# A third PSUM bank for the spread dt in a selective scan, and two softplus steps moved from VectorE to GpSimd

## The chip, the cores and the metric

The kernel runs on the 8 cores of one Trainium2 chip. Each pair of cores holds one batch row of 1024 tokens; both cores of a pair compute the scan over all tokens, and each then computes the rest for its half. There is no traffic between cores. The time is the device time of the slowest core in us. The kernel before takes 1067.68 us (median of 3 runs, 1066.74 to 1090.06).

A core has TensorE (PE in the rows, PEld its weight loads), VectorE (DVE), ScalarE (ACT), GpSimd (POOL) and the DMA queue of SyncE (SP). They run side by side and meet at semaphores; each does its own instructions in the order in which they were written.

## The reference

Input x is (4, 1024, 512). Two blocks are added to it, each behind a layer norm. The first is a Mamba block with an MLP behind it, the second attention with 16 heads. The change lies in the Mamba block's scan:

```python
z, x, Bc, Cc, dt_raw = split(u @ in_proj_w.T, [512, 128, 128, 512, 128])
dt = softplus(dt_raw @ dt_proj_w.T + dt_proj_b)          # (b, l, 512)
A = -exp(A_log)                                          # 512 channels x 32 states
for each token:                                          # h is channels x states
    h = exp(dt * A) * h + (dt * x) * B
    y = (h * C) summed over the 32 states
y = (y + x * D) * silu(z);  out = y @ out_proj_w.T
```

and then `h + silu(xn @ gate_w.T) * (xn @ up_w.T) @ down_w.T`. All is float32.

## The kernel before

`stage12` holds the projections and the scan. The 1024 tokens are two halves t = 0, 1 of 512. In each half the 512 x 32 pairs of channel and state are 128 tiles of 128 partitions x 512 tokens, numbered i (w = 128 t + i over both), 32 to each of the 8 iterations `it`. A tile passes five steps, one engine each:

- TensorE spreads dt over the partitions by a matmul with a 0/1 matrix into a bank of `dt_ps` (`spread_dt`, L881, matmul L885), and dt\*x into a bank of `dtx_ps` (`spread_dtx`, L887, matmul L899). Both have two banks.
- ScalarE turns the spread dt into exp(A dt), in the same PSUM bank (L580).
- VectorE multiplies the spread dtx by B into `dtxB` (`spread_b`, L700). In the second half ScalarE and GpSimd do it for one tile in four (`pooled`; L589, L401); the dtx matmul of such a tile is issued three tiles early.
- VectorE scans along the 512 tokens (`scan`, L717), from the bank of dt and `dtxB` into one of eight places of `h`.
- GpSimd multiplies h by C (L430), and TensorE sums four tiles at a time over the states (`sum_group`, L907), at steps w = 1 modulo 4.

Every engine has a loop `for w in range(256)` and does in step w its part of the scan, and then at most a few operations of other work, whose steps are constants at the head of `stage12`. VectorE does in step w `spread_b(w)` and then `scan(w - 1)`. TensorE does in step w dt of w, dtx of w + 1, perhaps a group sum, and then the other work. The dt matmul of w waits until scan w - 2 has read its bank: `scanned` at least w - 1.

The other work in the first half:

- Products of the input projection (`product`, L855), one chunk of three matmuls a step, in steps 1 to 35 (the rest of t = 0) and 44 to 103 (t = 1), into the two banks of `o_ps`. ScalarE takes each result out (`bring`, L460) in the step after its last chunk.
- Softplus for four blocks of each half, of which the first runs ahead of the loop and seven in it. With after = steps since the block's product: ScalarE writes mag = |a| and pos = max(a, 0) (1) and exp(-mag) into mag (2), VectorE w = 1 + mag into `one_e` (3), ScalarE ln w into `log_w` (4), VectorE in `soft_error` (L680) a guard that zeroes the logarithm where w is 1 (L683) and the error (w - 1) - mag into `one_e` (L684) (5), ScalarE 1/w = exp(-log_w) into `inv_w` (L495) (6), VectorE error / w (L224, `split_softplus` step 0) (7), and GpSimd three more operations at 7, 8, 9 (L226, L228, L231). ScalarE and VectorE split both results into heads and tails (`part_heads`, `part_tails`, L688 and L689) at 14 and 15, and SP stores them to memory, from where `load` brings them back in the layout of the tiles. The semaphore `soft` counts 12 for each block.
- The turns of x for t = 1 at steps 36, 38, 40, 42 (`turn`, L845, to `head_u`, L451, and `tail_u`, L664), through bank 0 of `uy_ps`, whose bank 1 is `y_ps`, where the group sums go.
- ScalarE copies the last column of each four tiles to `carry` (L595) at steps 1 modulo 4.

The other work in the second half (`first_half` on each engine): out_proj's weights from step 4, silu(z) at step 17 (ScalarE L513, which waits for z from memory), the out projection at 28 to 43, the second norm, four groups of transposes back at `BACK_AT` (L935, through o_ps and bank 0 of uy_ps, taken out by L535 and L770), and from step 64 eight sets of gate and up products of 8 steps each. In each set ScalarE computes a silu (L550), and for it loads a function table and then exp's table again; GpSimd makes two weight tails (L442).

Of the kernel before, what the change touches and what calls it, by code (L numbers as in the profile page):

```python
# [8 lines left out]
ALU = mybir.AluOpType  # L9
# [3 lines left out]
P = 128  # L13
# [9 lines left out]
TT = 512  # L23
# [17 lines left out]
def stage12(nc, d, persist):  # L41
# [40 lines left out]
    SOFT_EXP, SOFT_ONE, SOFT_LN, SOFT_ERROR, SOFT_INV, SOFT_SPLIT, SOFT_HEADS, SOFT_TAILS = 2, 3, 4, 5, 6, 7, 14, 15  # L82
# [4 lines left out]
    BACK_AT = (57, 58, 59, 61)  # L87
# [6 lines left out]
    NORM_STEPS, SOFT_STEPS = 15, 12  # L94
# [20 lines left out]
    with ExitStack() as ctx:  # L115
# [100 lines left out]
        def decay(w):  # L216
            return dt_ps[:, w % 2]

        def split_softplus(ops, eng, t, m, step):

            base = SOFT_STEPS * (NC * t + m)
            eng.wait_ge(soft, base + 6 + step)
            if step == 0:
                ops.tensor_tensor(inv_w, inv_w, one_e, ALU.mult).then_inc(soft, 1)  # L224
            elif step == 1:
                ops.tensor_tensor(log_w, log_w, inv_w, ALU.subtract).then_inc(soft, 1)  # L226
            elif step == 2:
                ops.tensor_tensor(log_w, log_w, pos, ALU.add).then_inc(soft, 1)  # L228
            else:
                eng.wait_ge(x_repeated[m % 2], 64 * ((NC * t + m) // 2 + 1))  # L230
                ops.tensor_tensor(inv_w, log_w, x_rep[:, m % 2, :], ALU.mult).then_inc(soft, 1)  # L231

        with nc.Block() as block:
# [161 lines left out]
            def _(pool):  # L395
# [23 lines left out]
                for w in range(UP * HALF_TILES):  # L419
# [26 lines left out]
            def _(act):  # L446
# [4 lines left out]
                def head_u(t, s):  # L451
# [5 lines left out]
                    nc.scalar.activation(u_head[:, :, P * s:P * (s + 1)], u_bank(t, s).rearrange("p (c t) -> p c t", c=NC),  # L457
# [31 lines left out]
                def soft_ln(t, m):  # L489
                    act.wait_ge(soft, SOFT_STEPS * (NC * t + m) + 2)  # L490
                    nc.scalar.activation(log_w, one_e, ACT.Ln).then_inc(soft, 1)

                def soft_inv(t, m):
                    act.wait_ge(soft, SOFT_STEPS * (NC * t + m) + 5)
                    nc.scalar.activation(inv_w, log_w, ACT.Exp, scale=-1.0).then_inc(soft, 1)  # L495

                def part_heads(t, m):
                    n = NC * t + m
                    act.wait_ge(soft, SOFT_STEPS * n + 10)
# [77 lines left out]
                for w in range(UP * HALF_TILES):  # L577
                    t, i = divmod(w, HALF_TILES)
                    act.wait_ge(dt_ready, w + 1)
                    nc.scalar.activation(decay(w), dt_ps[:, w % 2], ACT.Exp, scale=negA[:, i:i + 1]).then_inc(exp_done, 1)  # L580
# [16 lines left out]
                    if t == 0:  # L597
                        if i in (NORM_AT + 6, NORM_AT + 9):
                            root(1, (i - NORM_AT - 6) // 3)
                        s, j = divmod(i - TURN_AT, TURN_STEP)  # L600
                        if j == 0 and 0 <= s < NS:
                            head_u(1, s)
                        for half, name in AT:
                            if i == AT[half, name] + 1:
# [1663 lines left out]
```

## Time and profile before

| | |
|---|---|
| median of 3 runs | 1067.68 us |
| the profiled execution | 1071.33 us, span 1069.6 us on its slowest core |
| the other cores' spans | 1052.8 to 1065.9 us |
| busy: PE, DVE, ACT, POOL | 806.4, 768.6, 462.6, 603.2 us |
| scans, first and last start | 68.1 and 626.2 us |
| one scan; one dtx\*B | 1.21 (t = 0) and 1.27 us (t = 1); 0.67 us |
| exp of a tile; multiply by C | 0.66; 1.33 us |

All rows are of the slowest core. A row of windows gives start and end of a stretch in us from the span's start, its length, the busy us (and the number of instructions begun) of PE, PEld, DVE, ACT and POOL, the mean granted TensorE clock as a share of 2.4 GHz, the DMA engines' busy share and GB/s. A row of groups gives line, engine, operation, what it writes <- reads and the shapes, the count, then busy us and mean ns of one, then the engine's idle us before them and what ended it. A row of the timeline gives start and length in us, and in brackets the idle time ahead with what ended it; "issue" means that the profile shows no releaser. Busy time includes what an instruction stands for its data or its port once it has begun.

### The profile page before, as it was taken

Reading aid. Unit: us, or ns where it says so; the run is one execution under the profiler, and the core shown is the slowest. Engines: PE = TensorE matmul, PEld = TensorE weight load, DVE = VectorE, ACT = ScalarE, POOL = GpSimd, SP = SyncE. Lnnn points to the kernel's source line nnn. Section 1 sums busy time; section 2 is a strip of 40 time slices with the busy share of each in tenths; the row PEclk is TensorE's granted clock in tenths of the full one; section 3 lists DMA queues with packets and bytes.
Section 4 is the critical chain, followed back from the end, with each engine's and each line's share of the span. In section 5 each row is a group of like instructions: output and inputs, shape, how many; then the busy total and the mean of one; then the engine's idle time right before and its main releaser. Section 6 shows DMA issues by size and latency. Waiting matters only on the chain. (4 is left out here: it accounts for less than half of the span.)

```text
span 1069.6 us, 10408 instructions; the slowest of 8 cores (1052.8 to 1069.6 us)
## 1 busy us (share of the span) xinstructions
PE 806.4 (75%) x3420; PEld 484.2 (45%) x3420; DVE 768.6 (72%) x937; ACT 462.6 (43%) x742; POOL 603.2 (56%) x413
## 2 busy tenths in 40 slices
PE   1548757778866776877888847979789994399698
PEld 1424334334422223433444425867668783255355
DVE  5259999999999979988889846174655513466854
ACT  4334754554643453466565634233234210134252
POOL 3027567667767767788898945232322754044553
PEclk9868987868956656968899977999999997679699
DMA  6351633254172361410510028332331336917001
GB/s 169 118 109 49 159 83 82 82 111 111 53 148 80 63 163 39 99 50 24 144 40 30 1 70 291 93 89 89 118 112 46 131 135 179 217 37 189 21 1 40
DMA packets 75269, 103.34 MB, mean 97 GB/s; under 512 B 7376, under 2 KB 34256, under 8 KB 75216
## 3 DMA queue, kind: packets, MB, share of 16 engines
q1 hardware_dynamic: 75216, 102.68, 36.3%
q8 instruction: 27, 0.44, 0.2%
q14 instruction: 26, 0.21, 0.1%
HBM read 72.18 MB, written 28.31 MB: 94 GB/s over the span
## 5 line engine op out<-in xcount | busy, mean ns | idle before, releaser
L430 POOL TENSOR_TENSOR s_hc<-s_h,s_C_in 128x512 f32<-128x512 f32 x256 | 336.3, 1331 | 169.2 <-DVE s_h L717 88.8
L580 ACT ACTIVATE s_dt_ps<-s_dt_ps,s_negA 128x512 f32<-128x512 f32 x256 | 168.4, 662 | 267.6 <-PE s_dt_ps L885 267.2
L885 PE MATMUL s_dt_ps<-s_dt_in,s_spread 128*128 128x512 f32 x256 | 141.6, 557 | 115.0 <-DVE s_h L717 113.7
L717 DVE TENSOR_TENSOR_SCAN s_h<-s_dt_ps,s_carry,s_dtxB 128x512 f32<-128x512 f32 x128 | 161.8, 1271 | 28.0 <-issue 27.9
L700 DVE TENSOR_TENSOR s_dtxB<-s_dtx_ps,s_B_in 128x512 f32<-128x512 f32 x224 | 149.8, 669 | 29.6 <-PE s_dtx_ps L899 29.0
L885 PEld LDWEIGHTS s_dt_ps<-s_dt_in,s_spread 128*128 128x128 f32 x256 | 57.0, 223 | 220.9 <-DVE s_h L717 198.4
L717 DVE TENSOR_TENSOR_SCAN s_h<-s_dt_ps,s_dtxB 128x512 f32<-128x512 f32 x128 | 154.6, 1208 | 0.2 <-DVE s_dtxB L700 0.2
L899 PE MATMUL s_dtx_ps<-s_dtx_in,s_spread 128*128 128x512 f32 x256 | 119.3, 487 | 36.6 <-DMA s_B_in<-B_s 24.1
L1283 POOL TENSOR_TENSOR s_w_tail<-s_raw,s_w_head 128x1536 fp32r<-128x1536 f32 (+1 forms) x20 | 58.9, 2952 | 126.6 <-ACT s_w_head L1172 108.4
L907 PE MATMUL s_uy_ps<-s_hc,s_gather 128*32 128x512 f32 x512 | 92.1, 800 | 3.3 <-POOL s_hc L430 3.3
L1930 POOL TENSOR_TENSOR s_row_sum<-s_row_sum,s_prob 128x1536 f32<-128x1536 f32 (+1 forms) x12 | 46.4, 3870 | 79.1 <-PE s_y_ps L2101 66.8
L899 PEld LDWEIGHTS s_dtx_ps<-s_dtx_in,s_spread 128*128 128x128 f32 x256 | 59.6, 233 | 53.3 <-issue 24.5
L1985 DVE TENSOR_REDUCE s_mx<-s_s_ps 128x1 f32<-128x512 f32 (+1 forms) x80 | 45.5, 595 | 30.9 <-PE s_s_ps L2065 25.0
L36 PE MATMUL s_o_ps<-x_head,in_w_head 128*128 128x512 f32 x136 | 61.8, 454 | 4.8 <-DVE s_dt_w_tail L792 3.8
L37 PE MATMUL s_o_ps<-x_tail,in_w_head 128*128 128x512 f32 x136 | 56.9, 418 | 0.0
L401 POOL TENSOR_TENSOR s_dtxB<-s_x_repeated,s_B_in 128x512 f32<-128x512 f32 x32 | 41.5, 1296 | 27.3 <-PE s_uy_ps L907 19.3
L36 PE MATMUL s_gu_ps<-x_head,s_w_head 128*128 128x512 f32 x112 | 46.7, 417 | 13.2 <-ACT s_gate_up_squares L1249 9.0
L2085 PE MATMUL s_e_ps<-s_q_stack,s_k_stack 98*128 98x512 f32 (+3 forms) x128 | 46.6, 427 | 12.8 <-DMA s_q_stack<-s_nm_t 12.8
L38 PE MATMUL s_o_ps<-x_head,in_w_tail 128*128 128x512 f32 x136 | 55.7, 410 | 0.0
L2062 PE MATMUL s_s_ps<-s_k_stack,s_q_stack 96*128 96x512 f32 (+1 forms) x80 | 40.0, 534 | 16.6 <-DMA s_k_stack<-k_s 13.6
L36 PE MATMUL s_acc_ps<-s_w_head,in_w_head 128*128 128x512 f32 x88 | 36.6, 416 | 14.5 <-POOL s_w_tail L1283 13.8
L36 PEld LDWEIGHTS s_o_ps<-x_head,in_w_head 128*128 128x128 f32 x136 | 27.9, 205 | 41.7 <-issue 30.8
(328 smaller groups left out, 1590.6 us busy)
## 6 DMA issues: line engine op xcount, KB each, us to landing
s_C_in<-C_s SPq DMA_DIRECT2D x32, 256.0 KB, 7.1
s_k_stack<-k_s SPq DMA_DIRECT2D x9, 512.0 KB, 14.8
dt_s<-s_parts SPq DMA_DIRECT2D x32, 128.0 KB, 2.4
dtx_s<-s_parts SPq DMA_DIRECT2D x32, 128.0 KB, 2.5
s_dt_in<-dt_s SPq DMA_DIRECT2D x8, 512.0 KB, 6.1
s_dtx_in<-dtx_s SPq DMA_DIRECT2D x8, 512.0 KB, 7.0
k_s<-s_k_out SPq DMA_DIRECT2D x8, 512.0 KB, 2.8
s_raw<-down_w SPq DMA_DIRECT2D x15, 256.0 KB, 4.5
```

Of the source, the lines that this page charges most:

```text
L36: nc.tensor.matmul(out, w_head, x_head, start=first, stop=False)
L37: nc.tensor.matmul(out, w_head, x_tail, start=False, stop=False)
L38: return nc.tensor.matmul(out, w_tail, x_head, start=False, stop=last)
L430: nc.gpsimd.tensor_tensor(hc[:, w % 8], h[:, w % 8], C_in[:, it % 2, v % 4], ALU.mult).then_inc(multiplied, 1)
L580: nc.scalar.activation(decay(w), dt_ps[:, w % 2], ACT.Exp, scale=negA[:, i:i + 1]).then_inc(exp_done, 1)
L700: nc.vector.tensor_tensor(dtxB[:, w % BRING], dtx_ps[:, POSITION[w] % 2], B_in[:, it % 2], ALU.mult).then_inc(b_done, 1)
L717: nc.vector.tensor_tensor_scan(h[:, w % 8], decay(w), dtxB[:, w % BRING], start, ALU.mult, ALU.add).then_inc(scanned, 1)
L885: nc.tensor.matmul(dt_ps[:, w % 2], spread[:, sel], dt_in[:, u, half, :], start=True, stop=True).then_inc(dt_ready, 1)
L899: nc.tensor.matmul(dtx_ps[:, n % 2], spread[:, sel], dtx_in[:, u, half, :], start=True, stop=True).then_inc(dtx_ready, 1)
L907: last = nc.tensor.matmul(y_ps[STATE * r:STATE * (r + 1), :], gather[:, q], hc[:, (GROUP * g + r) % 8], start=q == 0, stop=q == TILES // G ...
L1283: nc.gpsimd.tensor_tensor(tail, source, head.bitcast(F32), ALU.subtract).then_inc(w_ready, 1)
L2085: nc.tensor.matmul(e_ps[:, hh, cols], k_st[0:QK + 2, it, hh, P * blk:P * (blk + 1)], q_st[0:QK + 2, it, hh, first_query(blk):OWN], start=T ...
```

## The change

- `dt_ps` gets a third bank, taken from `uy_ps`, of which only `y_ps` is left. Tile w uses bank w modulo 3; the dt matmul of w waits for scan w - 3. It is issued a step earlier: step w issues dtx of w + 1 first and then dt of w + 1.
- The turns and the transposes back use the two banks of `o_ps`. The turn s = 0 and 1 of t = 1 wait until ScalarE has emptied the banks; on ScalarE, `bring` comes ahead of `head_u` within a step. `BACK_AT` is (57, 58, 60, 62), and the third and fourth group wait for the tails of the first and second.
- Softplus has 13 counts. After Ln, ScalarE also copies w - 1 into `inv_w` (a copy with bias -1). VectorE keeps the guard alone (`soft_guard`). GpSimd makes the error, `inv_w` - mag into mag, at step 5, and its product with 1/w, now in `one_e`, at step 7; its other three operations move to 8, 9, 10. Ahead of the loop VectorE does these itself, as before.

```diff
-    SOFT_EXP, SOFT_ONE, SOFT_LN, SOFT_ERROR, SOFT_INV, SOFT_SPLIT, SOFT_HEADS, SOFT_TAILS = 2, 3, 4, 5, 6, 7, 14, 15
+    SOFT_EXP, SOFT_ONE, SOFT_LN, SOFT_GUARD, SOFT_ERROR, SOFT_INV, SOFT_SPLIT, SOFT_HEADS, SOFT_TAILS = 2, 3, 4, 5, 5, 6, 7, 14, 15
...
-    BACK_AT = (57, 58, 59, 61)
+    BACK_AT = (57, 58, 60, 62)
...
-        uy_ps = ps("uy_ps", [P, 2, TT])
-        y_ps = uy_ps[:, 1, :]
+        y_ps = ps("y_ps", [P, TT])[:, :]
         o_ps = ps("o_ps", [P, 2, TT])
-        dt_ps = ps("dt_ps", [P, 2, TT])
+        dt_ps = ps("dt_ps", [P, 3, TT])
...
-        back_bank = lambda c: o_ps[:, c % 3, :] if c % 3 < 2 else uy_ps[:, 0, :]
-        u_bank = lambda t, s: uy_ps[:, 0 if t else s % 2, :]
+        back_bank = lambda c: o_ps[:, c % 2, :]
+        u_bank = lambda s: o_ps[:, s % 2, :]
...
         def decay(w):
-            return dt_ps[:, w % 2]
+            return dt_ps[:, w % 3]
...
-            eng.wait_ge(soft, base + 6 + step)
+            eng.wait_ge(soft, base + 7 + step)
             if step == 0:
-                ops.tensor_tensor(inv_w, inv_w, one_e, ALU.mult).then_inc(soft, 1)
+                ops.tensor_tensor(one_e, one_e, mag, ALU.mult).then_inc(soft, 1)
             elif step == 1:
-                ops.tensor_tensor(log_w, log_w, inv_w, ALU.subtract).then_inc(soft, 1)
+                ops.tensor_tensor(log_w, log_w, one_e, ALU.subtract).then_inc(soft, 1)
...
+        def soft_error(ops, eng, t, m):
+
+            eng.wait_ge(soft, SOFT_STEPS * (NC * t + m) + 5)
+            ops.tensor_tensor(mag, inv_w, mag, ALU.subtract).then_inc(soft, 1)
...
-                            step = i - AT[half, f"dt{m}"] - SOFT_SPLIT + 1
-                            if 1 <= step < 4:
+                            after = i - AT[half, f"dt{m}"]
+                            if after == SOFT_ERROR:
+                                soft_error(nc.gpsimd, pool, half, m)
+                            step = after - SOFT_SPLIT
+                            if 0 <= step < 4:
                                 split_softplus(nc.gpsimd, pool, half, m, step)
...
                     nc.scalar.activation(log_w, one_e, ACT.Ln).then_inc(soft, 1)
+                    nc.scalar.activation(inv_w, one_e, ACT.Copy, bias=-1.0).then_inc(soft, 1)
...
-                    nc.scalar.activation(inv_w, log_w, ACT.Exp, scale=-1.0).then_inc(soft, 1)
+                    nc.scalar.activation(one_e, log_w, ACT.Exp, scale=-1.0).then_inc(soft, 1)
...
-                def soft_error(t, m):
+                def soft_guard(t, m):
                     dve.wait_ge(soft, SOFT_STEPS * (NC * t + m) + 3)
                     nc.vector.scalar_tensor_tensor(log_w, one_e, 1.0, log_w, ALU.is_gt, ALU.mult).then_inc(soft, 1)
-                    nc.vector.scalar_tensor_tensor(one_e, one_e, 1.0, mag, ALU.subtract, ALU.subtract).then_inc(soft, 1)
...
-                            if after == SOFT_SPLIT:
-                                split_softplus(nc.vector, dve, half, m, 0)
...
-                    if t or s >= 2:
-                        pe.wait_ge(u_tail_done, n if t else n - 1)
+                    if s >= 2:
+                        pe.wait_ge(u_tail_done, n - 1)
+                    elif t:
+                        pe.wait_ge(o_free[s], len(range(s, NOUT, 2)))
...
-                    if w >= 2:
-                        pe.wait_ge(scanned, w - 1)
-                    nc.tensor.matmul(dt_ps[:, w % 2], spread[:, sel], dt_in[:, u, half, :], start=True, stop=True).then_inc(dt_ready, 1)
+                    if w >= 3:
+                        pe.wait_ge(scanned, w - 2)
+                    nc.tensor.matmul(decay(w), spread[:, sel], dt_in[:, u, half, :], start=True, stop=True).then_inc(dt_ready, 1)
...
-                        if c >= 3:
-                            pe.wait_ge(u_tail_done, NS * UP + c - 2)
+                        if c >= 2:
+                            pe.wait_ge(u_tail_done, NS * UP + c - 1)
...
                 spread_dtx(0)
+                spread_dt(0)
                 for w in range(UP * HALF_TILES):
                     t, i = divmod(w, HALF_TILES)
-                    spread_dt(w)
                     for v in SPREADS[w]:
                         spread_dtx(v)
+                    if w + 1 < UP * HALF_TILES:
+                        spread_dt(w + 1)
                     if w >= 2 * GROUP and w % GROUP == 1:
                         sum_group(w // GROUP - 2)
```

## Rows read from the trace of the kernel before

**Rows 1.** Windows of the slowest core, columns as explained above

```profile
68.00:354.80 286.80, 213.56 (x751) 108.14 (x750) 277.05 (x328) 149.97 (x251) 193.31 (x149) 0.81 0.38 91
354.80:395.00 40.20, 28.99 (x78) 10.22 (x76) 33.97 (x38) 21.43 (x32) 31.02 (x24) 0.61 0.65 151
395.00:492.00 97.00, 72.54 (x242) 33.56 (x242) 91.21 (x103) 48.50 (x82) 75.34 (x58) 0.76 0.22 57
492.00:628.90 136.90, 113.96 (x453) 59.28 (x454) 118.50 (x130) 84.35 (x124) 121.38 (x96) 0.94 0.16 43
```

**Rows 2.** Groups of 68:354: busy us, mean ns of one, then idle before them

```profile
L717 DVE TENSOR_TENSOR_SCAN s_h<-s_dt_ps,s_dtxB 128x512 f32<-128x512 f32 x128 | 154.6, 1208 | 0.2 <-DVE s_dtxB L700 0.2
L700 DVE TENSOR_TENSOR s_dtxB<-s_dtx_ps,s_B_in 128x512 f32<-128x512 f32 x128 | 85.5, 668 | 9.1 <-PE s_dtx_ps L899 8.8
...
L885 PE MATMUL s_dt_ps<-s_dt_in,s_spread 128*128 128x512 f32 x127 | 71.4, 562 | 72.2 <-DVE s_h L717 71.7
...
L684 DVE SCALAR_TENSOR_TENSOR s_softplus<-s_softplus 128x512 f32<-128x512 f32 x7 | 11.3, 1614 | 0.0
...
L226 POOL TENSOR_TENSOR s_softplus<-s_softplus 128x512 f32<-128x512 f32 x7 | 9.0, 1287 | 0.0
...
L224 DVE TENSOR_TENSOR s_softplus<-s_softplus 128x512 f32<-128x512 f32 x7 | 4.6, 659 | 0.0
```

**Rows 3.** Timeline 311:314: start, us, engine, line, operation [idle before <-releaser]

```profile
311.56 0.66 DVE L683 SCALAR_TENSOR_TENSOR s_softplus<-s_softplus 128x512 f32<-128x512 f32 x1
...
311.71 1.64 POOL L430 TENSOR_TENSOR s_hc<-s_h,s_C_in 128x512 f32<-128x512 f32 x1 [0.43 <-DVE s_h L717]
...
312.14 1.76 DVE L684 SCALAR_TENSOR_TENSOR s_softplus<-s_softplus 128x512 f32<-128x512 f32 x1
```

**Rows 4.** Timeline 186:200, a late TensorE

```profile
189.22 0.63 PE L885 MATMUL s_dt_ps<-s_dt_in,s_spread 128*128 128x512 f32 x1
...
189.65 0.63 PE L899 MATMUL s_dtx_ps<-s_dtx_in,s_spread 128*128 128x512 f32 x1
...
190.21 1.94 PE L907 MATMUL s_uy_ps<-s_hc,s_gather 128*32 128x512 f32 x8
...
193.58 0.39 PE L899 MATMUL s_dtx_ps<-s_dtx_in,s_spread 128*128 128x512 f32 x1
...
194.01 0.69 DVE L700 TENSOR_TENSOR s_dtxB<-s_dtx_ps,s_B_in 128x512 f32<-128x512 f32 x1 [1.87 <-PE s_dtx_ps L899]
```

**Rows 5.** Waits of 354:628: us in total, times, longest

```profile
DVE s_h L717 <- issue: 27.9, 18, 5.0
```

**Rows 6.** Timeline 536:560, one gate-and-up set

```profile
537.52 0.66 ACT L580 ACTIVATE s_dt_ps<-s_dt_ps,s_negA 128x512 f32<-128x512 f32 x1 [1.80 <-PE s_dt_ps L885]
...
538.21 1.28 ACT L550 ACT_TABLE_LOAD   x1
...
539.50 0.60 ACT L550 ACTIVATE s_softplus<-s_o_ps 128x512 f32<-128x512 f32 x1
...
540.12 1.28 ACT L580 ACT_TABLE_LOAD   x1
...
541.41 1.24 ACT L580 ACTIVATE s_dt_ps<-s_dt_ps,s_negA 128x512 f32<-128x512 f32 x2
...
542.16 1.28 DVE L717 TENSOR_TENSOR_SCAN s_h<-s_dt_ps,s_carry,s_dtxB 128x512 f32<-128x512 f32 x1 [1.69 <-issue]
```

**Rows 7.** Timeline of GpSimd, 480:628

```profile
570.89 1.29 POOL L430 TENSOR_TENSOR s_hc<-s_h,s_C_in 128x512 f32<-128x512 f32 x1 [0.75 <-DVE s_h L717]
```

**Rows 8.** Timeline 388:404, the wait for z

```profile
390.27 1.91 ACT L513 ACTIVATE s_x_rows<-s_x_rows 128x2048 f32<-128x2048 f32 x1 [1.70 <-DMA s_x_rows<-z_s]
...
394.24 1.28 DVE L717 TENSOR_TENSOR_SCAN s_h<-s_dt_ps,s_carry,s_dtxB 128x512 f32<-128x512 f32 x1 [4.98 <-issue]
```

**Rows 9.** Timeline of VectorE, 490:560, tile 64 of the second half

```profile
498.84 1.28 DVE L717 TENSOR_TENSOR_SCAN s_h<-s_dt_ps,s_carry,s_dtxB 128x512 f32<-128x512 f32 x1 [1.89 <-issue]
```

**Rows 10.** Timeline of ScalarE, 36:48, the first softplus

```profile
39.95 1.28 ACT L495 ACT_TABLE_LOAD   x1
```

More of the change, by code:

```diff
@@ L92, in stage12 @@
     SET_STEPS = 4
-    NORM_STEPS, SOFT_STEPS = 15, 12
+    NORM_STEPS, SOFT_STEPS = 15, 13
     bank = lambda t, name: (NOUT * t + OUTS.index(name)) % 2
@@ L456, in head_u @@
                         act.wait_ge(out_ready, NOUT * t)
-                    nc.scalar.activation(u_head[:, :, P * s:P * (s + 1)], u_bank(t, s).rearrange("p (c t) -> p c t", c=NC),
+                    nc.scalar.activation(u_head[:, :, P * s:P * (s + 1)], u_bank(s).rearrange("p (c t) -> p c t", c=NC),
                                          ACT.Copy).then_inc(u_head_done, 1)
@@ L579, in _ @@
                     act.wait_ge(dt_ready, w + 1)
-                    nc.scalar.activation(decay(w), dt_ps[:, w % 2], ACT.Exp, scale=negA[:, i:i + 1]).then_inc(exp_done, 1)
+                    nc.scalar.activation(decay(w), decay(w), ACT.Exp, scale=negA[:, i:i + 1]).then_inc(exp_done, 1)
                     for v in SPREADS[w]:
@@ L599, in _ @@
                             root(1, (i - NORM_AT - 6) // 3)
+                        for half, name in AT:
+                            if i == AT[half, name] + 1:
+                                bring(half, name)
                         s, j = divmod(i - TURN_AT, TURN_STEP)
@@ L602, in _ @@
                             head_u(1, s)
-                        for half, name in AT:
-                            if i == AT[half, name] + 1:
-                                bring(half, name)
                         for half, m in SOFTS:
@@ L666, in tail_u @@
                     dve.wait_ge(u_head_done, NS * t + s + 1)
-                    nc.vector.tensor_tensor(u_tail[:, :, cols], u_bank(t, s).rearrange("p (c t) -> p c t", c=NC),
+                    nc.vector.tensor_tensor(u_tail[:, :, cols], u_bank(s).rearrange("p (c t) -> p c t", c=NC),
                                             u_head[:, :, cols].bitcast(F32), ALU.subtract).then_inc(u_tail_done, 1)
@@ L796, in _ @@
                 soft_one(0, 0)
-                soft_error(0, 0)
+                soft_guard(0, 0)
+                soft_error(nc.vector, dve, 0, 0)
                 for step in range(4):
@@ L829, in _ @@
                                 soft_one(half, m)
-                            if after == SOFT_ERROR:
-                                soft_error(half, m)
-                            if after == SOFT_SPLIT:
-                                split_softplus(nc.vector, dve, half, m, 0)
+                            if after == SOFT_GUARD:
+                                soft_guard(half, m)
                             if after == SOFT_TAILS:
@@ L847, in turn @@
                     pe.wait_ge(normed, NORM_STEPS * t + 12 + s)
-                    if t or s >= 2:
-                        pe.wait_ge(u_tail_done, n if t else n - 1)
+                    if s >= 2:
+                        pe.wait_ge(u_tail_done, n - 1)
+                    elif t:
+                        pe.wait_ge(o_free[s], len(range(s, NOUT, 2)))
                     for c in range(NC):
-                        last = nc.tensor.transpose(u_bank(t, s)[:, P * c:P * (c + 1)], xb[:, s, P * c:P * (c + 1)], ident[:, :])
+                        last = nc.tensor.transpose(u_bank(s)[:, P * c:P * (c + 1)], xb[:, s, P * c:P * (c + 1)], ident[:, :])
                     last.then_inc(turned, 1)
```

4 lines of the change are left out of this document (2 added, 2 removed).

## The prediction

> **What bounds the kernel now.** I read the cores first: the slowest spans 1069.6 us, the others 1052.8 to 1065.9, so this is one ordinary execution. Everything the diff touches lies in the scan stage, so next the windows [rows 1]. In the first half of the sequence (68 to 354.8) VectorE is busy 277 of 286.8 us: it is the bound, with 9.8 us idle. In the second half the picture changes in three steps: 6.2 us idle of 40.2, 5.8 of 97, and 18.4 of 136.9, and in the last GpSimd is busy 121.4 us, more than VectorE's 118.5. So there are two stages with two limits, and each part of the change has to be read against its own.
>
> Then the groups of the first half [rows 2]. Per tile VectorE makes dtx\*B (0.67 us) and a scan (1.21 us). What it makes beside them is the softplus work, and two groups of seven stand out: the error term takes 1.61 us each, the product with 1/w 0.66. The timeline says why [rows 3]: guard and error are the same kind of instruction on the same size, the guard starts at 311.56 and takes 0.66, GpSimd's multiply starts at 311.71, and the error term behind it takes 1.76. VectorE stood some 1.1 us for GpSimd there. The idle 9 us of VectorE are waits for the dtx matmul. The late case [rows 4]: TensorE makes dt, dtx, the group sum (1.94 us at the lower of its two clock levels, 1.2 GHz), a product, dt again and then the dtx that VectorE has stood 1.87 us for.
>
> In the second half 27.9 us of VectorE's idle time stand ahead of the scan, 18 times [rows 5]. The view names no releaser, so I looked at the timeline [rows 6]: between one decay exp (537.52) and the next (541.41) ScalarE loads silu's table, runs silu and loads exp's table again, 3.2 us; the scan starts as soon as the exp behind it ends, after 1.69 us idle. In the same sets GpSimd stands only some 0.75 us [rows 7].
>
> **The change, part by part.**
> *Softplus work leaves VectorE.* Seven error terms and seven products leave the loop: 7 x (1.61 + 0.66) = 15.9 us. Durations in the timeline overlap the next instruction by 0.08 us (311.56 + 0.66 is past 312.14 [rows 3]), 14 times, so 14.8 us. All of it is on the bound engine: -14.8.
>
> *GpSimd takes them up:* 14 operations of 1.29 us as its others of that shape [rows 2], 18 us in a half in which it is busy 193 of 287 [rows 1]. Per softplus that is five operations in tiles 5, 7, 8, 9, 10 on top of the multiply; GpSimd falls behind the scans by about half a tile each time, the ring of h has eight slots, and there are 17 tiles until the next softplus. Cost nothing, as long as scans are not held for `multiplied`; if this cover were gone the cost would be at most 18 us. VectorE makes such an operation in 0.66 us alone [rows 2, 3]. The Trainium skill (GPSIMD Engine Reference, 4.1 Engine selection) speaks against the move: elementwise work belongs on VectorE, two-input operations being about twice as slow on GpSimd. The trace agrees in the ratio, 1.29 to 0.66; by that rule alone the move would lose 14 x 0.63 = 8.8 us, but it counts engine time and not which engine is the bound.
>
> *ScalarE gets a copy with bias -1* behind each Ln. The trace has none; the nearest are its copies, exps and silus of this size, 0.59 to 0.66 us [rows 6]. In the loop it lies in ScalarE's idle half (150 busy of 287 [rows 1]): nothing. In the first softplus, ahead of the loop, it delays the exp table load at 39.95 [rows 10], and then 1/w and all behind it; what is won there (the error beside 1/w) was hidden under this load already. +0.5, bounds 0 and 0.7.
>
> *The third bank, first half.* The dt matmul of w+1 is issued in step w behind the dtx matmul and waits for scan w-2, the same scan that dt of w waited for. So TensorE gets nothing earlier, but it is one dt and one dtx ahead when the scan releases it. In the late case [rows 4] two matmuls at 0.43 us spacing drop out between release and the late dtx: 0.86 of the 1.87 us. Bounds for the 8.8 us of such waits [rows 2]: all gone, or none, and beyond that more of them, as VectorE now arrives sooner. TensorE stood 72 us for scans in this half, which speaks for few new ones. I take -4.5 and +2 for new ones: -2.5. ScalarE's carry copy (steps 1 modulo 4) now has to wait for scan w-2, with the next exp behind it; that exp needs the same scan through its matmul, so nothing.
>
> *The third bank, second half.* With its exp a tile (1.8 us) ahead, ScalarE's 3.2 us of silu no longer end behind the scan: each stall of about 1.7 us could go. What comes next is GpSimd. In 492 to 628.9 the idle 18.4 of VectorE cannot all go, since GpSimd has 15.5 idle. The sets repeat every 16.3 us with 0.75 us of GpSimd idle [rows 7], some eight of them: 6 us, and 2.5 us from the looser first sets: -8.5, bounds 4 and 15.5. In 395 to 492 GpSimd has 21.7 idle and VectorE 5.8: -4.5. In 354.8 to 395 I take nothing: there ScalarE waits 1.70 us for z from memory, and silu of four blocks (1.91) and two tables stand between the arrival and the next exp [rows 8]. The load hangs on a store of y some 25 us earlier, in the same loop, so arriving at it a tile sooner makes the wait longer and the scan at 394.24 no earlier; its 4.98 us remain.
>
> *The two shared banks.* Transposes use the output banks. The last block of the way back moves a tile (61 to 62), so the first gate product at tile 64 waits for a VectorE operation one tile later, with the dtx matmul queued behind. The stall of 1.89 us two tiles on [rows 9] absorbs it; I leave that stall in. The single turn at tile 36 waits for dt3's two copies; TensorE has three tiles of work ahead for VectorE there. Nothing, at worst 2 us each. No DMA is moved and no queue of SP changes its order.
>
> *Sum:* -14.8 - 2.5 - 4.5 - 8.5 + 0.5 = -29.8. The profiled execution took 1071.3 us (span 1069.6 and 1.7 around it), 3.6 more than the median of 1067.7. 1071.3 - 29.8 = 1041.5, and against the median **1038**.
>
> **Rivals.**
> *TensorE becomes the bound of the first half* (chance 0.12). If it ran at the lower level throughout, 256 spreads, 79 products of three (steps 1 to 35 and 44 to 103, less the gaps that softplus leaves) and 30 group sums cost 256 x 0.43 + 237 x 0.43 + 30 x 1.94 = 270 us, more than the 269.5 I leave, and with the tiles without a product, where it waits for scans, about what it is now. Then only the second half gains: 1067.7 - 13 = 1055. Against it: the mean granted clock is 0.81 there [rows 1], and in the late case the clock rose (0.39 at 193.58 against 0.63 before) just after TensorE had worked without a break.
>
> *The port is paid elsewhere* (0.12). Guards and the parts' tails still read two SBUF operands on VectorE, 21 of them, and GpSimd is now busier around them. Each can stand 1.1 us (1.76 less 0.66 [rows 3]): 23 us at most, half of it likely in this case, 1050. The guard in rows 3 came first and GpSimd waited (1.64 for 1.29), which speaks against. The Trainium skill (SBUF — State Buffer, "SBUF: two separate sides") has it that whichever of the two starts first holds the pair for its whole instruction.
>
> *The lead is no lead* (0.06): the matmul still waits for the same scan, and what is freed is lost where stage 3 starts. About 1063.
>
> *Slower* (0.07). A bring of step w+1 on ScalarE used to find its product done, because dt of w+1 was queued behind it. Now exp w+1 runs first and ScalarE stands for the product: up to a group sum (1.94), three matmuls (1.3) and the copy (0.6), 3.8 us ahead of exp w+2, against 5.3 us of three tiles of VectorE. The slack of 1.5 us decides: where a table load of 1.28 or a full bank adds more, every bring stalls the scan. 25 brings in the first half x 1.5 us = 37: 1038 + 37 = 1075. Against it: ScalarE is busy half the time, and no scan of the first half waits today (0.2 us [rows 2]).
>
> **How the numbers follow.** The forecast has 0.63. Its own range is 1026 (all 8.8 of dtx waits and 12 us of the sets gone) to 1047. The first two rivals reach 1056, so the range is 1026 to 1056; outside lie the last two rivals and some of the tails. About 2% (21 us, 1046) is what a measurement of this kernel tells from no change. Faster: 0.58 of the forecast, some of the port case, 0.65. Same: 0.30. Slower by over 2%: 0.05.
>
> **What would show it.** The first half takes 268 to 271 us instead of 286.8, VectorE's groups of 1.61 and 0.66 us are gone and guards stay near 0.7. The idle time ahead of the scan falls from 27.9 to about 14, of which some 5 at the wait for z. Sets come every 15.6 us with GpSimd hardly idle. I am wrong if waits for dtx grow past 15 us, if guards or tails stretch, or if ScalarE waits for products ahead of its brings.

## The result, and the profile after

The changed kernel takes 1051.83 us (median of 5 runs, 1048.28 to 1057.58); on the same chip the kernel before took 1069.13 (1066.74 to 1090.06, 5 runs). The ratio is 0.9847, 95% interval 0.9802 to 0.9893. Run twice more on the chip, the change gave 0.9802 (0.9752 to 0.9853) and 0.9835 (0.9799 to 0.9871). No interval reaches 1, so it is faster, by some 16 to 21 us (1.5 to 2.0%). That is less than the 2% from which on the prediction spoke of "faster" (chance 0.65); by its own measure this is "same" (0.30). The forecast was 29.8 us.

In the profiled execution of after, the cores of one die had a lower granted clock, so I compare core 7, on the other die, with core 7 of before (the core of all rows above), and for the stages I take medians over the eight cores. First the four windows of [rows 1] in the kernel after, cut at the same tiles:

```profile
67.10:337.90 270.80, 216.99 (x752) 110.16 (x750) 267.56 (x315) 154.06 (x259) 207.93 (x163) 0.81 0.41 97
337.90:377.00 39.10, 23.45 (x78) 8.83 (x76) 33.02 (x37) 20.29 (x31) 30.74 (x24) 0.72 0.66 155
377.00:470.00 93.00, 66.66 (x242) 31.91 (x242) 92.02 (x104) 50.14 (x84) 75.04 (x58) 0.79 0.23 60
470.00:601.50 131.50, 106.70 (x451) 62.48 (x451) 122.12 (x129) 85.00 (x123) 121.05 (x96) 0.92 0.17 44
```

The second number is the length: 16.0, 1.1, 4.0 and 5.4 us less than in [rows 1]. The fifth pair is VectorE. In the first half it made 13 instructions fewer and was busy only 9.5 us less, where 15.9 us of instructions were taken from it. In the last window it was busy 3.6 us **more** (122.12 against 118.50) for one instruction fewer. Something else on VectorE has grown. The groups of its operations on two SBUF operands show it, first of before, then of after (whole execution, core 7; busy us, mean ns of one, idle before):

```profile
L780 DVE TENSOR_TENSOR in_w_tail<-s_softplus,in_w_head 128x512 fp32r<-128x512 f32 x8 | 8.2, 1024 | 1.2 <-ACT in_w_head L554 1.2
L688 DVE TENSOR_TENSOR s_parts<-s_softplus,s_parts 128x512 fp32r<-128x512 f32 x8 | 8.6, 1070 | 1.2 <-ACT s_parts L503 1.2
```

```profile
L707 DVE TENSOR_TENSOR s_dtxB<-s_dtx_ps,s_B_in 128x512 f32<-128x512 f32 x224 | 149.4, 667 | 24.5 <-PE s_dtx_ps L906 24.1
L695 DVE TENSOR_TENSOR s_parts<-s_softplus,s_parts 128x512 fp32r<-128x512 f32 x8 | 19.2, 2395 | 1.2 <-ACT s_parts L511 1.2
L787 DVE TENSOR_TENSOR in_w_tail<-s_softplus,in_w_head 128x512 fp32r<-128x512 f32 x8 | 12.8, 1602 | 0.7 <-ACT in_w_head L562 0.7
L696 DVE TENSOR_TENSOR s_parts<-s_softplus,s_parts 128x512 fp32r<-128x512 f32 x8 | 6.5, 812 | 0.0
L691 DVE SCALAR_TENSOR_TENSOR s_softplus<-s_softplus 128x512 f32<-128x512 f32 x8 | 5.5, 683 | 1.5 <-ACT s_softplus L498 1.5
```

The first tail of a part (L688, now L695) went from 1.07 to 2.40 us each and the tail in the gate and up sets (L780, now L787) from 1.02 to 1.60. The second part's tail (L689 before, 9.7 us) fell to 6.5, and the guard (L683 before, 0.78 us; now L691) to 0.68. dtx\*B, with one operand in PSUM, is where it was: 0.667 against 0.668 in [rows 2].

The timeline of one first tail in the kernel after (start, length, engine; GpSimd, the two tails of VectorE, and ScalarE's two copies that they wait for):

```profile
206.27 1.26 POOL L434 TENSOR_TENSOR s_hc<-s_h,s_C_in 128x512 f32<-128x512 f32 x1
...
207.50 1.25 POOL L230 TENSOR_TENSOR s_softplus<-s_softplus,s_x_repeated 128x512 f32<-128x512 f32 x1
...
208.72 4.95 POOL L434 TENSOR_TENSOR s_hc<-s_h,s_C_in 128x512 f32<-128x512 f32 x4
208.79 0.63 ACT L510 ACTIVATE s_parts<-s_softplus 128x512 fp32r<-128x512 f32 x1 [1.91 <-POOL s_softplus L230]
...
209.32 0.61 ACT L511 ACTIVATE s_parts<-s_softplus 128x512 fp32r<-128x512 f32 x1
...
210.54 3.68 DVE L695 TENSOR_TENSOR s_parts<-s_softplus,s_parts 128x512 fp32r<-128x512 f32 x1
...
214.15 0.68 DVE L696 TENSOR_TENSOR s_parts<-s_softplus,s_parts 128x512 fp32r<-128x512 f32 x1
```

GpSimd works off its backlog without a gap: its four multiplies by C run from 208.72 to 213.67. The tail begins at 210.54, with the copies it waits for done at 209.93, and ends at 214.22, 0.55 us after the string's end. The one behind it, with GpSimd out of work, takes 0.68. The same line took 4.00 us at 246.25 and 3.87 at 315.58.

Ahead of the scan, idle time did what was forecast. In the second half (354 to 628 in [rows 5]) the waits ahead of the scan fell from 27.9 us to this:

```profile
DVE s_h L724 <- issue: 12.1, 9, 6.2
DVE s_dtxB L707 <- PE s_dtx_ps L906: 3.3, 3, 2.2
```

The longest is still the wait for z, the 4.98 of [rows 8], now 6.16:

```profile
377.07 1.28 DVE L724 TENSOR_TENSOR_SCAN s_h<-s_dt_ps,s_carry,s_dtxB 128x512 f32<-128x512 f32 x1 [6.16 <-issue]
```

### The profile page after: what moved, and what is told of

The parts are those of the page before. It is cut to its first block and busy times, and to the rows that moved or that the text cites. A ratio compares the mean times of both kernels' runs of the same rounds, so it can differ in the third digit from the quotient of the medians.

```text
span 1049.8 us, 10416 instructions; the slowest of 8 cores (1021.7 to 1049.8 us)
## 1 busy us (share of the span) xinstructions
PE 803.6 (77%) x3420; PEld 498.9 (48%) x3420; DVE 763.5 (73%) x923; ACT 468.5 (45%) x750; POOL 615.7 (59%) x427
## 5 line engine op out<-in xcount | busy, mean ns | idle before, releaser
L892 PE MATMUL s_dt_ps<-s_dt_in,s_spread 128*128 128x512 f32 x256 | 129.1, 504 | 35.5 <-DVE s_h L724 34.9
L906 PEld LDWEIGHTS s_dtx_ps<-s_dtx_in,s_spread 128*128 128x128 f32 x256 | 55.2, 216 | 156.9 <-DVE s_dtxB L707 116.6
L914 PE MATMUL s_y_ps<-s_hc,s_gather 128*32 128x512 f32 x512 | 87.6, 764 | 2.9 <-POOL s_hc L434 2.9
L1994 DVE TENSOR_REDUCE s_mx<-s_s_ps 128x1 f32<-128x512 f32 (+1 forms) x80 | 45.6, 595 | 33.6 <-PE s_s_ps L2074 27.5
L2094 PE MATMUL s_e_ps<-s_q_stack,s_k_stack 98*128 98x512 f32 (+3 forms) x128 | 47.6, 435 | 10.2 <-DMA s_q_stack<-s_nm_t 10.2
L36 PE MATMUL s_gu_ps<-x_head,s_w_head 128*128 128x512 f32 x112 | 50.4, 450 | 6.4 <-ACT s_gate_up_squares L1258 4.6
L2071 PE MATMUL s_s_ps<-s_k_stack,s_q_stack 96*128 96x512 f32 (+1 forms) x80 | 41.6, 556 | 15.8 <-DMA s_k_stack<-k_s 13.2
L405 POOL TENSOR_TENSOR s_dtxB<-s_x_repeated,s_B_in 128x512 f32<-128x512 f32 x32 | 41.4, 1295 | 18.5 <-PE s_y_ps L914 13.8
L37 PE MATMUL s_gu_ps<-x_tail,s_w_head 128*128 128x512 f32 x112 | 49.5, 442 | 0.0
L38 PE MATMUL s_gu_ps<-x_head,s_w_tail 128*128 128x512 f32 x112 | 49.3, 440 | 0.0
```

The costliest lines, as they stand in the source:

```text
L36: nc.tensor.matmul(out, w_head, x_head, start=first, stop=False)
L37: nc.tensor.matmul(out, w_head, x_tail, start=False, stop=False)
L38: return nc.tensor.matmul(out, w_tail, x_head, start=False, stop=last)
L892: nc.tensor.matmul(decay(w), spread[:, sel], dt_in[:, u, half, :], start=True, stop=True).then_inc(dt_ready, 1)
L906: nc.tensor.matmul(dtx_ps[:, n % 2], spread[:, sel], dtx_in[:, u, half, :], start=True, stop=True).then_inc(dtx_ready, 1)
L914: last = nc.tensor.matmul(y_ps[STATE * r:STATE * (r + 1), :], gather[:, q], hc[:, (GROUP * g + r) % 8], start=q == 0, stop=q == TILES // G ...
```

## The experiments

The theory after the first result: both parts work, and each gives back about half, because VectorE's operations on two SBUF operands stand for GpSimd, which is busier (softplus) or was expected to have less slack (the sets). Rivals were that the two parts disturb each other, that the gate and up sets are held by TensorE's order or by ScalarE's table loads, and that the third bank alone, not GpSimd, stretches what is behind it. The edits are to the kernel after unless said otherwise.

This table is computed from the traces: medians over the eight cores in us, for the first half's scans, the second half's, VectorE's idle time in each, the seven first and seven second part tails in the loop, and the seven of the eight gate and up tails that start ahead of the last scan (in "first half" and "second half" a scan's start is the cut).

| run | first half | second half | idle 1 | idle 2 | tail 1 | tail 2 | gate-up tail | median us |
|---|---|---|---|---|---|---|---|---|
| before | 284.5 | 269.6 | 9.1 | 28.5 | 7.2 | 10.1 | 7.5 | 1069.13 |
| after | 268.0 | 261.6 | 1.5 | 14.2 | 16.9 | 6.9 | 14.7 | 1051.83 |
| e0_after | 267.3 | 262.4 | 1.6 | 15.2 | 15.0 | 8.0 | 14.7 | 1048.3 |
| e10_after_again | 266.9 | 262.6 | 1.6 | 14.0 | 14.4 | 8.0 | 15.3 | 1047.65 |
| e1_bank_alone | 276.9 | 261.9 | 3.0 | 14.9 | 6.8 | 9.1 | 14.7 | 1056.68 |
| e2_softplus_alone | 277.1 | 269.6 | 10.7 | 28.5 | 14.0 | 8.0 | 7.2 | 1063.12 |
| e3_order | 272.4 | 260.9 | 6.6 | 11.6 | 14.3 | 8.0 | 15.8 | 1047.49 |
| e4_tails16 | 265.4 | 262.6 | 1.2 | 14.4 | 13.8 | 7.5 | 14.9 | 1043.23 |
| e5_memset | 251.4 | 250.0 | 1.5 | 14.6 | none | none | none | 1023.62 |
| e6_pool_less | 268.1 | 252.5 | 1.5 | 8.1 | 16.8 | 6.9 | 8.3 | 1049.75 |
| e7_error_only | 278.8 | 262.0 | 7.8 | 14.4 | 7.5 | 10.1 | 14.4 | 1056.94 |
| e8_less_tails16 | 267.6 | 252.6 | 2.3 | 9.1 | 16.8 | 6.3 | 7.6 | 1034.69 |
| e9_less_tails17 | 264.7 | 254.0 | 1.4 | 8.8 | 11.6 | 8.0 | 8.3 | 1033.28 |
| e11_before_less | 284.6 | 268.1 | 9.3 | 22.5 | 6.9 | 10.1 | 6.7 | 1078.35 |

e4, e5, e7 and e8 were timed once, and e11 twice (1068.8 and 1087.9); what these say is read from the stages, not from the time.

**The change again, and each part alone.** e0 is the kernel after, unchanged. e1 has the third bank with the old softplus, e2 the new softplus with two banks:

```diff
# e1, against the kernel after
-                            after = i - AT[half, f"dt{m}"]
-                            if after == SOFT_ERROR:
-                                soft_error(nc.gpsimd, pool, half, m)
-                            step = after - SOFT_SPLIT
-                            if 0 <= step < 4:
+                            step = i - AT[half, f"dt{m}"] - SOFT_SPLIT + 1
+                            if 1 <= step < 4:
...
-                    nc.scalar.activation(inv_w, one_e, ACT.Copy, bias=-1.0).then_inc(soft, 1)
...
+                    nc.vector.scalar_tensor_tensor(one_e, one_e, 1.0, mag, ALU.subtract, ALU.subtract).then_inc(soft, 1)
...
+                            if after == SOFT_SPLIT:
+                                split_softplus(nc.vector, dve, half, m, 0)
# e2, against the kernel before: the same lines the other way round
```

> The changed kernel again, beside its parts and on the same chip. Both theories: as measured before, 14 to 19 us under the kernel before; first half of the scan near 268 us (284.5 before), second half near 262 (269.6), a wait of about 0.7 us of VectorE ahead of the scan in each gate-and-up set.

> Third bank, early dt matmul and shared output banks alone; softplus as before. Theory A (two gains that add, and the port takes part of the second): VectorE's waits for dtx in the first half fall from 9 us to 2 to 3, its part tails stay at 1.0 and 1.3 us; first half 278, second half 261 to 263 as in the changed kernel; 12 to 15 us under the kernel before. Rival B (the first half gained by softplus alone, TensorE's waits are only shifted): first half 283 to 285, and 8 us under the kernel before in all.

> The softplus move alone, two dt banks as before. Theory A: the error (11.3 us) and the product (4.6) leave VectorE, but its first part tail grows from 1.07 to over 2 us as GpSimd comes there with a backlog, so the first half falls by 7 to 9 us only, to 276; second half unchanged at 269 to 271; 6 to 9 us under the kernel before. Rival B: the tails grow because TensorE runs ahead, not because GpSimd has more work; then they stay at 1.1 us here, and the first half falls by 14 to 16 us.

e1 gave 0.988 (0.9831 to 0.9928), e2 0.9939 (0.991 to 0.9969). The parts add: the first half gains 7.6 with the bank, 7.4 with softplus, and 16.5 to 17.6 with both, 1.5 to 2.6 more than the sum; the second gains 7.7 with the bank and nothing with softplus. So they don't disturb each other. In e2 the 14.8 us of work that left VectorE come down to 7.4 by three things that grew in the first half (medians over the eight cores): the two part tails together by 4.6 us, idle time by 1.5, and the norm of the next x (L670 in e2, from 3.4 to 4.5) by 1.1. The table also says which part stretches which tail. The bank alone leaves the parts' tails and stretches the gate and up tail (core 7, whole execution, so the part's eighth tail ahead of the loop is in it):

```profile
L779 DVE TENSOR_TENSOR in_w_tail<-s_softplus,in_w_head 128x512 fp32r<-128x512 f32 x8 | 12.9, 1610 | 0.7 <-ACT in_w_head L553 0.7
...
L687 DVE TENSOR_TENSOR s_parts<-s_softplus,s_parts 128x512 fp32r<-128x512 f32 x8 | 7.5, 932 | 1.2 <-ACT s_parts L502 1.2
```

Softplus alone does the opposite:

```profile
L696 DVE TENSOR_TENSOR s_parts<-s_softplus,s_parts 128x512 fp32r<-128x512 f32 x8 | 14.7, 1834 | 1.2 <-ACT s_parts L512 1.2
...
L788 DVE TENSOR_TENSOR in_w_tail<-s_softplus,in_w_head 128x512 fp32r<-128x512 f32 x8 | 7.4, 923 | 0.9 <-ACT in_w_head L563 0.9
```

**The order of the two matmuls.** In the sets of after some stalls remain. One of them on core 7, with the gate and up tail ahead of it:

```profile
589.86 2.94 POOL L434 TENSOR_TENSOR s_hc<-s_h,s_C_in 128x512 f32<-128x512 f32 x2
589.89 1.78 DVE L787 TENSOR_TENSOR in_w_tail<-s_softplus,in_w_head 128x512 fp32r<-128x512 f32 x1
...
592.33 0.50 PE L906 MATMUL s_dtx_ps<-s_dtx_in,s_spread 128*128 128x512 f32 x1 [2.28 <-DVE s_dtxB L707]
...
592.67 0.39 PE L892 MATMUL s_dt_ps<-s_dt_in,s_spread 128*128 128x512 f32 x1
...
593.10 0.66 ACT L588 ACTIVATE s_dt_ps<-s_dt_ps,s_negA 128x512 f32<-128x512 f32 x1 [3.05 <-PE s_dt_ps L892]
...
593.78 1.28 ACT L558 ACT_TABLE_LOAD   x1
...
597.74 2.46 DVE L724 TENSOR_TENSOR_SCAN s_h<-s_dt_ps,s_carry,s_dtxB 128x512 f32<-128x512 f32 x2 [0.73 <-issue]
```

The dt matmul stood behind a dtx matmul that waited 2.28 us for dtx\*B, and with it ScalarE, whose silu and two tables then ended 0.73 us late. e3 turns the order within the step; a wait for loaded data, which the dtx matmul made for both, now stands ahead of the dt matmul too:

```diff
+                    if w and w % TILES == 0:
+                        pe.wait_ge(loaded[u], 16 * DMAS * (w // TILES // 2 + 1))
...
+                    if w + 1 < UP * HALF_TILES:
+                        spread_dt(w + 1)
                     for v in SPREADS[w]:
                         spread_dtx(v)
-                    if w + 1 < UP * HALF_TILES:
-                        spread_dt(w + 1)
```

> The changed kernel with the dt matmul of w+1 issued ahead of the dtx matmuls of the step. Theory A: in the changed kernel the dt matmul stands behind a dtx matmul that waits for VectorE's dtx*B at steps 0 modulo 4, so the exp has almost no lead where silu follows it; with the order turned the waits of 0.7 to 1.05 us ahead of the scan in the sets vanish and the second half falls by 2 to 5 us, to 258, with GpSimd without idle time in the sets; waits for dtx in the first half grow by 1 to 2 us. Rival B (GpSimd or its port bound the sets): the waits ahead of the scan vanish, but the gate-and-up tails grow by as much, and the second half stays at 261 to 263.

The ratio was 0.9791 (0.9739 to 0.9843), by its interval no different from after. The waits ahead of the scan in the sets went: in the second half of core 7 one is left, that for z.

```profile
DVE s_dtxB L707 <- PE s_dtx_ps L908: 6.0, 6, 2.6
DVE s_h L724 <- issue: 5.0, 1, 5.0
```

The second half gained only 1.5 us of it (258 was expected), and the gate and up tail took 15.8 instead of 14.7. In the first half the turned order cost 5 us, where 1 to 2 were expected: idle time rose from 1.6 to 6.6, waits for the dtx matmul that now runs behind dt. So of the third bank's gain of 7.6 us in the first half most belongs to dtx being issued ahead of dt.

**Without the tails.** e5 leaves the tails out and fills their place with zeros:

```diff
-                    nc.vector.tensor_tensor(parts[:, 1, :].bitcast(F32R), log_w, parts[:, 0, :], ALU.subtract)
-                    nc.vector.tensor_tensor(parts[:, 3, :].bitcast(F32R), inv_w, parts[:, 2, :], ALU.subtract).then_inc(soft, 1)
+                    nc.vector.memset(parts[:, 1, :], 0.0)
+                    nc.vector.memset(parts[:, 3, :], 0.0).then_inc(soft, 1)
...
+                        nc.vector.memset(persist["gu_tail"][:, n, :].bitcast(F32), 0.0).then_inc(hidden, 1)
```

> The changed kernel with VectorE's part tails (16 operations) and gate-and-up tails (8) replaced by a write of zeros of the same size, which reads nothing: the tails of both splits are left out of the computation. Theory A (these stand for the port): no long ones are left, the first half falls by 14 to 18 us, to 250 to 253, of which about 6 are the work itself; in the second half GpSimd binds the sets, so that only 2 to 6 us of the 15 go and VectorE's idle time ahead of the scans grows. Rival B (the long durations are waits that come back elsewhere in any case): the first half falls by the 6 us of work only.

The first half took 251.4 us, 15.9 less than e0, the second 250.0, 12.4 less: 28.3 together. The 21 tails of the table's columns take 37.7 us in e0, and a memset takes 0.485 (10.2 for 21), so 27.5 of it is the tails, us for us on the path. Undisturbed, at 0.66 each, they would be 13.9 (an estimate): some 24 of the 37.7 us is standing for GpSimd, where in the kernel before it was some 11 (24.8 less 13.9). The sets went from 34.0, 33.7, 34.0 us for 16 tiles to 29.8 three times (medians over the eight cores, from tile 72 of the half on), so TensorE, ScalarE and GpSimd can do a set of 8 tiles in 14.9 us; the sets' pace of 17 us is none of theirs. That misses the expectation, in which GpSimd bound the sets and only 2 to 6 us would go: GpSimd costs here by making VectorE's tails long. And GpSimd's string is as long without the tails; here around one softplus (core 7, GpSimd):

```profile
191.09 1.28 POOL L235 TENSOR_TENSOR s_softplus<-s_softplus 128x512 f32<-128x512 f32 x1
192.33 2.52 POOL L434 TENSOR_TENSOR s_hc<-s_h,s_C_in 128x512 f32<-128x512 f32 x2
194.80 1.28 POOL L223 TENSOR_TENSOR s_softplus<-s_softplus 128x512 f32<-128x512 f32 x1
...
202.19 1.27 POOL L230 TENSOR_TENSOR s_softplus<-s_softplus,s_x_repeated 128x512 f32<-128x512 f32 x1
203.42 6.20 POOL L434 TENSOR_TENSOR s_hc<-s_h,s_C_in 128x512 f32<-128x512 f32 x5
209.95 1.29 POOL L434 TENSOR_TENSOR s_hc<-s_h,s_C_in 128x512 f32<-128x512 f32 x1 [0.33 <-DVE s_h L724]
```

From step 5 of softplus GpSimd has no gap for 18.5 us (191.09 to 209.6), in which VectorE begins ten scans, and the multiplies at its end run in the steps where the tails come.

**Less on GpSimd.** e6 gives one of the two dtx\*B that GpSimd makes in a set of eight tiles back to VectorE, 0.67 us a set; ScalarE's copy of 0.60 us for it goes too. e11 does the same to the kernel before. e7 gives softplus's product back to VectorE (step 7) and leaves the error on GpSimd.

```diff
# e6, e11
-    pooled = lambda w: HALF_TILES <= w < TILES_ALL and w % 4 == LEAD
+    pooled = lambda w: HALF_TILES <= w < TILES_ALL and w % (8 if w >= HALF_TILES + SETS_AT else 4) == LEAD
# e7
-                            step = after - SOFT_SPLIT
-                            if 0 <= step < 4:
+                            step = after - SOFT_SPLIT + 1
+                            if 1 <= step < 4:
...
+                            if after == SOFT_SPLIT:
+                                split_softplus(nc.vector, dve, half, m, 0)
```

> The changed kernel with one of the two dtx*B products of each set of 8 tiles given back from GpSimd and ScalarE to VectorE, from tile 64 of the second half on (8 operations in all). Theory A (GpSimd and the port bind the sets): although VectorE has 8 x 0.58 us more to do, the gate-and-up tails shrink from 15 to 9 to 11 us, the waits of 0.7 us ahead of the scan go, and the second half falls by 3 to 7 us, to 256 to 259. Rival B (VectorE's own work or ScalarE's silu bind the sets): the second half grows by up to 4.6 us, to 263 to 267.

> The kernel before (two dt banks, old softplus) with one dtx*B less on GpSimd and ScalarE in each set from tile 64 of the second half on. 16 tiles of sets take 33.8 us in the kernel before, 34.0 in the changed one and 31 with the third bank and one dtx*B less. Theory A (the third bank takes the wait for silu away, but its gain shows only once GpSimd has room): here the wait of 1.7 us stays, filled by 0.6 us of dtx*B at most; 16 tiles take 32.8 to 34, second half 267 to 270. Rival C (the third bank is worth nothing in the sets, the room on GpSimd gives all): 16 tiles take 31 us, second half 260 to 262.

> The changed kernel with the product error times 1/w back on VectorE at step 7; GpSimd makes the error and three more, four operations as against five. Theory A (each operation adds to the string that the part tails then stand for): the first tail falls from 15 to about 11 us, while the product costs VectorE 5 to 10 us, since it now meets a GpSimd that is behind; first half 267 to 271. Rival B (the tails do not hang on GpSimd's count): tails stay at 15 us and the first half rises by 5 us, to 272.

e6: the second half took 252.5 us, 9.9 less than e0, with **more** work on VectorE (256 to 259 was expected), and the gate and up tail is back at 8.3 (here all eight of core 7):

```profile
L787 DVE TENSOR_TENSOR in_w_tail<-s_softplus,in_w_head 128x512 fp32r<-128x512 f32 x8 | 9.0, 1125 | 0.7 <-ACT in_w_head L562 0.7
```

Sixteen tiles of the sets took 31.7, 30.9 and 30.2 us. In e11, with two banks, they took 32.6, 33.8 and 32.6, and the second half gained 1.5 us. So the third bank gains 2 us for 16 tiles where GpSimd has room, and nothing where it has none (34.0 with the bank, 33.8 without). From tile 64 to the last scan the medians are 132.3 us before, 132.8 with the bank (e0), 131.9 with the room alone (e11) and 123.6 with both (e6): neither is a gain by itself, and together they are worth 8.7. ScalarE's copy that went is not what did it, as e5 keeps it and has the sets at 14.9 us; for the same reason TensorE and the tables don't hold the sets of after. The measured time of e6 scattered (1041.2 to 1059.4, ratio 0.9825, 0.973 to 0.9919) and can't be told from that of after.

e7: the first tail fell back to 7.5 us, but now the product stood on VectorE, and ahead of it was a wait for GpSimd's error (core 7, the seven in the loop):

```profile
L223 DVE TENSOR_TENSOR s_softplus<-s_softplus 128x512 f32<-128x512 f32 x7 | 11.1, 1591 | 5.3 <-POOL s_softplus L235 5.3
...
L695 DVE TENSOR_TENSOR s_parts<-s_softplus,s_parts 128x512 fp32r<-128x512 f32 x7 | 7.4, 1059 | 0.0
```

The first half took 278.8 us, 11 more than with both operations on GpSimd. It moved back 4.6 us of work ([rows 2]) and paid 16.4 for it, with 5.4 won back at the two tails (medians). The expectation had 267 to 271 us and a first tail of 11, its rival 272: both missed. The short tail doesn't show alone that one operation less on GpSimd is enough, since VectorE now stands at step 7 while GpSimd catches up.

**The tails later.** If the string ends two tiles behind the tails, tails one or two steps later would miss it:

```diff
-    SOFT_HEADS, SOFT_TAILS = 14, 15
+    SOFT_HEADS, SOFT_TAILS = 15, 16      # e4; e8 is this with e6's edit; e9 has 16, 17 with e6's edit
```

> The changed kernel with heads and part tails a step later (15 and 16 instead of 14 and 15). Theory A (VectorE stands at the part tails until GpSimd has worked off the string that the five softplus operations left): with one more tile to catch up, the first tail falls from 15 us for eight to 9 to 12, and the first half of the scan by 3 to 6 us, to 262 to 264. Rival B (the tails only meet GpSimd at random, backlog or not): they stay at 15 and 8 us and the first half at 267 to 268.

> The same with heads and part tails one step later (15 and 16). Theory A: between the two, first half 264 to 266, second half 252 to 254. Rival B: as at 14 and 15.

> The changed kernel with one dtx*B less on GpSimd per set (as in the experiment before) and with heads and part tails two steps later (16 and 17). Theory A (without the tails in its way GpSimd needs some 18.5 us from step 5 to work off its string, ten and a half tiles, that is until step 15 or 16): at step 17 it has caught up, the first tail falls from 15 us for eight to 6 to 8, the first half to 260 to 262, the second half stays at 252 to 254; 8 to 14 us under the changed kernel. Rival B (the tails meet GpSimd wherever they stand): first half 265 to 268. What could spoil it: ScalarE's bring of the next block waits for the tails one step before it.

> The changed kernel beside these, on the same chip: 17 to 21 us under the kernel before, first half 267 to 268, second half 261 to 263.

One step later brought 1.9 us in the first half of e4, and cost 0.5 in that of e8 (267.6 against 267.1, the mean of e0 and e10), with tail 1 at 13.8 and 16.8: a miss, hardly more than two executions differ. Two steps later (e9) tail 1 fell to 11.6 and the first half to 264.7, 2.2 less than e10 on the same chip. That is a miss too: the theory had 6 to 8 and 260 to 262, its rival ("the tails meet GpSimd wherever they stand") 265 to 268. So the tails stand for GpSimd, but no step was found that is clear of its string, and why is not shown. e9 is the fastest kernel that computes all: 1033.28 us (6 runs, 1024.7 to 1037.6), ratio 0.9671 (0.963 to 0.9712), beside 0.9835 for the kernel after on the same chip. By the stages most of that is e6's edit (8.6 us of the second half against 2.2 of the first).

## Why the prediction was right, and where it was not

The time lies in the range and the direction was right, the forecast of 1038 is some 10 to 14 us too low. The median cores' change of the first half is -16.5 (forecast -17.3) and of the second -8.0 (forecast -13.0). The agreement in the first half is luck: softplus brought too little and the bank too much. Of the rest, the start of the scans stayed (65.7 to 66.0), and what follows them took 438 to 442 us against 437.6; why is not known.

- **Softplus leaves VectorE, -14.8: half of it came.** The instructions left as forecast (15.9 us busy). What failed is "GpSimd takes them up ... Cost nothing": the only cost that I let in was a scan held for `multiplied`, and none was. Most of the cost came by the tails: 17.3 us for both before, 22.4 to 23.8 in three executions after, 5.1 to 6.5 us more. Without the third bank this part gave 7.4 us. The rival of the port described it, with the wrong place: the guards took 0.68 each, less than the 0.78 before, and the tails, which I priced at 1.1 us of waiting at most, waited up to 3.3 each.
- **The rule of the Trainium skill (GPSIMD Engine Reference, 4.1 Engine selection)** that elementwise work belongs on VectorE would by itself have made the move a loss of 8.8; it gained 7.4 alone. The engine that bounds the half counted for more than the engine time, and still half the gain was lost by way of the slower engine.
- **Third bank, first half, -2.5: mis-sized, -7.6.** Idle time on VectorE fell from 9.1 to 1.5 us, and to 3.0 in e1. I had granted half of the 8.8 us of dtx waits and added 2 for new ones. e3 shows what I sized too small: that dtx now stands ahead of dt in the queue is worth about 5 us by itself.
- **Third bank, 395 to 492, -4.5: right**, -4.0 on core 7. **354.8 to 395, nothing: nearly right**, -1.1, the wait for z stayed as reasoned. Cut by tiles over all eight cores, though, the 64 tiles ahead of the sets, which end a few tiles behind these two windows, went from 137.4 to 128.5 us: all of the second half's gain lies there.
- **Sets, -8.5: the step that failed.** On core 7 the last window is 5.4 us shorter, but the comparison of like with like over 48 tiles of the sets gives 33.8, 33.3, 33.9 before and 34.0, 33.7, 34.0 after (e0): nothing. A stall of 1.69 us fell to 0.73 ([rows 6] and 597.74 above), and on core 7 the idle time ahead of the scan fell from 27.9 to 12.1 us, as I wrote that it would ("to about 14"). From tile 64 to the last scan VectorE's idle time fell from 17.2 to 9.1 us, and 7.2 us came back in the gate and up tails. I had the limit, GpSimd's 0.75 us idle a set [rows 7], but took a full GpSimd to be a bound on the pace alone, and not a price on VectorE before that bound is reached.
- **The shared banks, nothing: right within about 1 us.** Around tile 64 (60 to 70) VectorE's waits were 2.7 us before and 3.3 (after) to 3.8 (e0); the stall of [rows 9] absorbed most.
- **ScalarE's copy, +0.5:** not to be told from nothing. **TensorE as the bound** did not happen: the granted clock was 0.81 as before and VectorE is busy 267.56 of 270.80 us. **Slower** did not happen, but its mechanism did: in the first half ScalarE stood for products 15 times, 16.6 us in all and 2.9 at most, where it was 1.5 us before (e1 18.7, e2 0.4: it comes with the third bank). It cost next to nothing, since VectorE stands idle only 1.5 us in that half. The sign that I had named for it, ScalarE waiting for products ahead of its brings, was thus there without the loss.

The shares are shown by e1 and e2; that GpSimd's load is what takes the gain of the sets is shown by e5, e6 and e11; that the string of GpSimd stretches the first tail is shown by its timeline, by e2 and e5, and by where the long tails end (last section), with e4, e8 and e9 as misses on where a tail would be clear of it.

## What to carry to other kernels

Work that is moved off the bounding VectorE onto GpSimd is not free while GpSimd has idle time on average: look for VectorE's operations with two SBUF operands that come within the backlog, and price each at up to the backlog's rest. When a wait is removed, ask which engine is within a few per cent of full in that stage, and look for the gain in the length of instructions as well as in idle time. Where two matmuls swap places in a queue by the way, cost the swap as a change of its own.

## What the runs showed of the hardware

One VectorE operation of 0.66 us lasted 3.68 to 4.00 us beside GpSimd operations that take 1.24 us each back to back. In the timeline above it began within GpSimd's second multiply of four, and finished 0.55 us after the fourth, so it stood for two whole operations that began after it. It was no accident: of the 2184 tails in the scans of the thirteen traces that have them, 1557 took over 0.8 us, each of these began while a GpSimd operation ran, and each ended between 0.54 and 0.56 us after the end of one.

The Trainium skill (SBUF — State Buffer, "SBUF: two separate sides") has the shared port pair as an exclusive lock, held by whichever instruction of the two starts first for its whole length. The lock, and its limit to reads of two SBUF operands, agree with the trace: dtx\*B beside it keeps its 0.667 us. By that rule the tail would have gone ahead of the third multiply and taken at most some 1.9 us (1.24 and 0.66), as the error's 1.76 in [rows 3]; the measured 3.68 decides, and it reads as VectorE losing the pair to the next GpSimd instruction as well. Where GpSimd paused by 0.26 us or more behind an operation, the tail always got in (699 times). Where the next operation followed without a pause, the tail got in 858 times, and that next one then took 1.66 to 1.78 us instead of 1.28; 758 times it did not. What decides between these last two is not settled.
